# Four message-passing layers on a graph: side tiles every 14 quads instead of 16, and the preparing stage rearranged

### What does this kernel compute?

```python
edge_index = jnp.stack([src, dst])
h = jnp.maximum(_layernorm(x, axis=-1), 0.0)
# L0: weighted messages summed by src, + bias, batch norm, relu, + feature
x = x + _L0_gnn_ref(h, L0_gnn_weight, L0_gnn_bias, L0_gnn_bn_gamma, L0_gnn_bn_beta, edge_weight, src, dst)
h = jnp.maximum(_layernorm(x, axis=-1), 0.0)
# L1: hw = einsum('ni,rio->nro', h, weight); segment_sum(hw[src, rel], dst)
x = x + _L1_gnn_ref(h, L1_gnn_weight, src, dst, edge_type_8)
h = jnp.maximum(_layernorm(x, axis=-1), 0.0)
# L2: 8 heads, leaky alpha of x[src] and x[dst], softmax over each dst, sum of x[src] * alpha
x = x + _L2_gnn_ref(h, edge_index, L2_gnn_att)
h = jnp.maximum(_layernorm(x, axis=-1), 0.0)
# L3: scores = sum(Q[dst] * K[src]) * scale + (edge_attr_32 @ We + be); softmax; sum of V[src]; @ Wo + bo
x = x + _L3_gnn_ref(h, edge_index, edge_attr_32, ...)
```

### What was edited?

1. Side tiles of the attention passes: one every 14 quads instead of 16, 13 instead of 11; SyncE's 128 rows are spread over 14 quads. In the relational pass the tiles lie 56 apart instead of 60, which makes 14 instead of 13, the last one tile 760 instead of 752. Their indices are sent with one DMA per tile.
2. Preparing stage: the 29 loads of constants by ScalarE move behind the attribute rounds; the normed rows of the first two layers' norming go into `nodes` and not into the room of the records, so that GpSimd's fill of the records comes at the start; 14 of the 54 counts are taken by ScalarE, as sums of signs.
3. The bias `be` is added to the scores in four parts beside the storing of the last blocks of the relational tables, not in one piece later; `att_blk` is made later.

```diff
-SIDE_ATT = tuple(QUAD * (SIDE_FROM + SIDE_STEPS * (i + 1) + 1) + QUAD - 1 for i in range(11))
+ATT_SIDE_STEPS = 14
+SIDE_ATT = tuple(QUAD * (SIDE_FROM + ATT_SIDE_STEPS * (i + 1) + 1) + QUAD - 1 for i in range(13))
...
-SIDE = tuple(t - (QUAD if t // QUAD in DENSE else 0) for t in range(32, T_REAL - 24, 60))
+SIDE = tuple(t - (QUAD if t // QUAD in DENSE else 0) for t in range(32, T_REAL - 24, 56))
...
+ACT_COUNTS = 14
...
-        zero_rows = work[:, 2 * NB * F:2 * NB * F + max(TM_A - P_CUT * EC // P, TM_B - (E - P_CUT * EC) // P) * MSG]
+        zero_rows = arena[:, N_OH:N_OH + max(TM_A - P_CUT * EC // P, TM_B - (E - P_CUT * EC) // P) * MSG]
...
             def side_store(idx, tiles):
+                with nc.allow_non_contiguous_dma("one index of each partition, for the rows of a tile"):
+                    for i, t in enumerate(tiles):
+                        sp.dma_start(side_all[i].rearrange("(p o) -> p o", o=1), idx[:, t:t + 1]).then_inc(side_idx, 16)
...
-                        if k % 2 == 0:
-                            _, rows = nc.values_load_multi_w_load_instructions(
-                                side_rows[i:i + 1, SIDE_ROWS * k:SIDE_ROWS * (k + 2)], engines=[ENG.SP], min_val=0,
...
-                        for j in range(SIDE_ROWS):
-                            row = SIDE_ROWS * k + j
+                        for row in range(P * k // ATT_SIDE_STEPS, P * (k + 1) // ATT_SIDE_STEPS):
+                            if row % BODY == 0:
+                                _, rows = nc.values_load_multi_w_load_instructions(
+                                    side_rows[i:i + 1, row:row + BODY], engines=[ENG.SP], min_val=0,
...
             nc.gpsimd.memset(zero_rows, 0.0).then_inc(row_zero, 1)
-            pool.wait_ge(work_free, 1)
-            pool.wait_ge(h_t, NB)
+            nc.gpsimd.memset(recs[:, :, POS_ + 1:REC], 0.0).then_inc(work_zero, 1)
...
             for b in early:
                 norm(0, b)
-            load_consts()
...
+                if b == 0:
+                    act.wait_ge(rows_added, 1)
                 nc.scalar.activation(nodes[:, b, :], pout(b)[:, 0:F], ACT.Copy).then_inc(h_out, 1)
+                if b == 0:
+                    act.wait_ge(edges_in, 4 * 16)
+                if b < ACT_COUNTS:
+                    nc.scalar.activation(unused_act[:, b % 2 * EC:(b % 2 + 1) * EC], dst_i, ACT.Sign,
+                                         bias=thr_half[:, b:b + 1], scale=-1.0, accum_out=signs[:, b:b + 1])\
+                        .then_inc(some_counted, 1)
...
             biases_out(ATT_ROUNDS - 1, ATT_STEPS - 1)
+            load_consts()
...
             for b in range(NBX + 1):
-                V.tensor_scalar(unused[b % 2], key, thr[:, b:b + 1], 0.0, ALU.is_lt, ALU.add,
-                                accum_out=cum[:, 0, b:b + 1])
+                if b >= ACT_COUNTS:
+                    V.tensor_scalar(unused[1], key, thr[:, b:b + 1], 0.0, ALU.is_lt, ALU.add,
+                                    accum_out=cum[:, 0, b:b + 1])
                 V.tensor_scalar(unused[2 + b % 2], cnt, thr[:, b:b + 1], 0.0, ALU.is_lt, ALU.add,
                                 accum_out=cum[:, 1, b:b + 1])
-                if b % 2 == 1:
+                if b % 2 == 1 or b >= ACT_COUNTS:
                     drain()
+            dve.wait_ge(some_counted, ACT_COUNTS)
+            V.tensor_scalar(cum[:, 0, 0:ACT_COUNTS], signs[:], 0.5, EC / 2.0, ALU.mult, ALU.add)
...
             for b in range(made, NB):
                 block_out(1, b, rel_out)
+                i = b - made
+                if i < 4:
+                    ts = slice(i * (T // 4), (i + 1) * (T // 4))
+                    V.tensor_tensor(sc_t[:, ts, :], sc_t[:, ts, :], rep(be[:], T // 4), ALU.add)
...
-            V.tensor_tensor(sc_t, sc_t, rep(be[:], T), ALU.add)
```

More of the change, by code:

```diff
@@ L175, in gnn @@
         thr = sb("thr", [P, NKEY])
+        thr_half = sb("thr_half", [P, ACT_COUNTS])
+        signs = sb("signs", [P, ACT_COUNTS])
         head_mask = sb("head_mask", [P, HEADS])
@@ L329, in gnn @@
         unused = [hits[0], hits[1], flat_acc[:, 0:EC], flat_acc[:, 3 * T:3 * T + EC]]
+        unused_act = onehot[:, 2, :, :].rearrange("p a b -> p (a b)").bitcast(BF16)
         base_ps = psA[:, 2:4, :].rearrange("p a (b c) -> p (a b) c", c=P)
@@ L366, in gnn @@
         work_zero = sem("work_zero")
-        work_free = sem("work_free")
+        rows_added = sem("rows_added")
+        some_counted = sem("some_counted")
         iota_set = sem("iota_set")
@@ L632, in _, with side_load, side_indices @@
             msgs_p = msgs.rearrange("(p t) w -> p (t w)", t=TM)
+            side_sent = [0]
             def side_store(idx, tiles):
-                k = len(tiles)
[L637 to L644, removed]
+                with nc.allow_non_contiguous_dma("one index of each partition, for the rows of a tile"):
+                    for i, t in enumerate(tiles):
+                        sp.dma_start(side_all[i].rearrange("(p o) -> p o", o=1), idx[:, t:t + 1]).then_inc(side_idx, 16)
+                side_sent[0] += 16 * len(tiles)
+            def side_load(tiles):
+                k = len(tiles)
+                sp.wait_ge(side_idx, side_sent[0])
                 sp.dma_start(side_rows[0:k, :], side_all[0:k, :]).then_inc(side_idx, 16)
-            def side_indices(idx, tiles, n):
+                side_sent[0] += 16
+            def side_indices(idx, tiles):
                 side_store(idx, tiles)
-                side_load(tiles, n)
-                sp.wait_ge(side_idx, 32 * n + 32)
+                side_load(tiles)
+                sp.wait_ge(side_idx, side_sent[0])
             def load_turned(n, table, ring):
@@ L666, in load_turned @@
                             sp.wait_ge(tab_out[i], 16 * tab_at[m][i])
-                    i, k = divmod(q - SIDE_FROM, SIDE_STEPS)
+                    i, k = divmod(q - SIDE_FROM, ATT_SIDE_STEPS)
                     if 0 <= i < len(SIDE_ATT):
@@ L670, in load_turned @@
                             sp.wait_ge(beside_out[i % 2], 16 * (at[i % 2] + i // 2))
-                        if k % 2 == 0:
-                            _, rows = nc.values_load_multi_w_load_instructions(
-                                side_rows[i:i + 1, SIDE_ROWS * k:SIDE_ROWS * (k + 2)], engines=[ENG.SP], min_val=0,
-                                max_val=NB * P - 1,
-                                skip_runtime_bounds_check_because="the indices point to rows of the table")
-                        for j in range(SIDE_ROWS):
-                            row = SIDE_ROWS * k + j
+                        for row in range(P * k // ATT_SIDE_STEPS, P * (k + 1) // ATT_SIDE_STEPS):
+                            if row % BODY == 0:
+                                _, rows = nc.values_load_multi_w_load_instructions(
+                                    side_rows[i:i + 1, row:row + BODY], engines=[ENG.SP], min_val=0,
+                                    max_val=NB * P - 1,
+                                    skip_runtime_bounds_check_because="the indices point to rows of the table")
                             sp.dma_start(beside[row:row + 1, i % 2, 0:width],
-                                         table[bass.ds(rows[SIDE_ROWS * (k % 2) + j], 1), :]).then_inc(beside_in[i % 2], 16)
+                                         table[bass.ds(rows[row % BODY], 1), :]).then_inc(beside_in[i % 2], 16)
                     if 0 <= i - 1 < len(SIDE_ATT) and k == 0:
@@ L735, in _ @@
                 if i == 4:
-                    side_load(SIDE_L0, 0)
+                    side_load(SIDE_L0)
                 if i == 7:
-                    sp.wait_ge(side_idx, 32)
+                    sp.wait_ge(side_idx, side_sent[0])
                 if q < NQ_A:
@@ L764, in _ @@
                 load_half(h * HALF, h % RING)
-            side_indices(idx_b, SIDE, 1)
+            side_indices(idx_b, SIDE)
             for b in range(NB):
@@ L796, in _ @@
                 load_keys(k)
-            side_indices(idx_a, SIDE_ATT, 2)
+            side_indices(idx_a, SIDE_ATT)
             for i, bs in enumerate(GAT_STORES):
@@ L847, in _ @@
             nc.gpsimd.memset(zero_rows, 0.0).then_inc(row_zero, 1)
-            pool.wait_ge(work_free, 1)
-            pool.wait_ge(h_t, NB)
+            nc.gpsimd.memset(recs[:, :, POS_ + 1:REC], 0.0).then_inc(work_zero, 1)
             pool.wait_ge(tail_out, 32)
-            nc.gpsimd.memset(recs[:, :, POS_ + 1:REC], 0.0).then_inc(work_zero, 1)
             pool.wait_ge(row_zero, 2)
@@ L995, in norm @@
                         act.wait_ge(ln_rs, at_ln[n] + 1)
-                    nc.scalar.activation(H[:, b, :], X[:, b, :], ACT.Relu, bias=col[:, 6, b:b + 1],
+                    nc.scalar.activation(nodes[:, b, :], X[:, b, :], ACT.Relu, bias=col[:, 6, b:b + 1],
                                          scale=col[:, 5, b:b + 1]).then_inc(h_blk, 1)
@@ L1208, in wait_block @@
                         pe.wait_ge(h_rdy, at_rdy[n] + 1)
```

(15 more changed lines are left out.)

### What did one profiled run look like?

The page is one execution under the profiler, slowest core; times in us unless marked ns, Lnnn a source line. Parts: engine busy times, 40 slices in busy tenths (PEclk is TensorE's granted clock), DMA queues, the critical chain, the costliest instruction groups (busy, mean ns, idle before and its releaser), DMA issues. The chain is left out here.

```text
span 4473.0 us, 81819 instructions
## 1 busy us (share of the span) xinstructions
PE 3259.0 (73%) x18711; PEld 2707.3 (61%) x18711; DVE 2550.4 (57%) x6675; ACT 1506.1 (34%) x3935; POOL 3089.0 (69%) x3183
## 2 busy tenths in 40 slices
PE   5775544555956488888876888987986777777777
PEld 5765444545953356665656776876874666566665
DVE  8863333333743355455544555555556777777777
ACT  3221111110005334444443444444434444444442
POOL 1657777777723777777767777777763777777773
PEclk7577766777977699999976667567576888887888
DMA  4444367337933122222234444444433555555553
GB/s 132 184 127 137 134 120 120 135 131 248 377 126 142 50 62 62 62 60 61 62 73 109 112 110 113 112 110 114 111 92 110 161 158 164 157 163 165 159 162 89
DMA packets 288248, 567.87 MB, mean 127 GB/s; under 512 B 86169, under 2 KB 109627, under 8 KB 286590
## 3 DMA queue, kind: packets, MB, share of 16 engines
q0 software_dynamic: 114704, 268.05, 22.6%
q1 hardware_dynamic: 162708, 277.50, 19.9%
q10 hardware_dynamic: 10378, 17.13, 1.1%
HBM read 410.30 MB, written 150.02 MB: 125 GB/s over the span
## 5 line engine op out<-in xcount | busy, mean ns | idle before, releaser
L905 POOL DMA_INDIRECT msgs<-work,idx_a x797 | 766.6, 962 | 280.9 <-issue 232.1
L921 POOL DMA_INDIRECT work<-rel_table,idx_b x721 | 705.5, 979 | 357.5 <-issue 352.9
L936 POOL DMA_INDIRECT work<-kv_table,idx_a x795 | 764.1, 961 | 263.6 <-issue 259.4
L936 POOL DMA_INDIRECT work<-gat_table,idx_a x795 | 758.2, 954 | 260.3 <-issue 259.0
L1012 ACT ACTIVATE arena<-iota,dst_local 128x128 f32<-128x128 f32 x1616 | 513.9, 389 | 531.6 <-PE banks L1270 519.3
L1283 PE MATMUL banks<-work,arena 128*128 128x136 f32 x3232 | 647.6, 362 | 35.2 <-DVE work L1731 28.5
L1283 PEld LDWEIGHTS banks<-work,arena 128*128 128x128 f32 x3232 | 582.3, 261 | 104.0 <-issue 89.7
L1456 PE MATMUL banks<-nodes,work 128*128 x1616 | 320.5, 361 | 343.7 <-ACT work L1093 343.6
L1456 PEld LDWEIGHTS banks<-nodes,work 128*128 128x128 f32 x1616 | 281.9, 262 | 388.4 <-issue 388.1
L1141 ACT ACTIVATE arena<-iota,dst_local 128x128 f32<-128x128 f32 x808 | 257.4, 390 | 484.4 <-PE banks L1551 478.7
L1270 PE MATMUL banks<-nil 128*128 128x272 bf16 x1616 | 415.5, 349 | 0.0
(11 more groups left out here) (368 smaller groups left out, 5766.2 us busy)
## 6 DMA issues: line engine op xcount, KB each, us to landing
work<-msgs SPq DMA_DIRECT2D x105, 516.0 KB, 6.4
attr<-turned_all SPq DMA_DIRECT2D x204, 256.0 KB
turned_all<-work SPq DMA_DIRECT2D x202, 256.0 KB
w_rel<-turned_all SPq DMA_DIRECT2D x200, 256.0 KB
bn<-rel_table SPq DMA_DIRECT2D x1664, 0.5 KB
bn<-gat_table SPq DMA_DIRECT2D x1408, 0.5 KB
bn<-kv_table SPq DMA_DIRECT2D x1408, 1.0 KB
msgs<-bn SPq DMA_DIRECT2D x1152, 0.5 KB
```

What stands on the lines that cost most here:

```text
L905: nc.gpsimd.indirect_dma_start(msgs_all, bass.IndirectOffsetOnAxis(ap=idx_a[:, t:t + 1], axis=0), msg_ring[:, t % SPAN, :], None).then_inc ...
L921: nc.gpsimd.indirect_dma_start(row_ring[:, t % SPAN, :], None, rel_table, bass.IndirectOffsetOnAxis(ap=idx_b[:, t:t + 1], axis=0)).then_in ...
L936: nc.gpsimd.indirect_dma_start(ring[:, t % SPAN, :], None, table, bass.IndirectOffsetOnAxis(ap=idx_a[:, t:t + 1], axis=0)).then_inc(quad_d ...
```

### How fast was the old version?

| | before |
|---|---|
| time, median of 3 | 4464.51 us |
| profiled execution | 4475.0 us, span 4473.0 us |
| GpSimd busy | 3089.0 us (69%) |
| TensorE / VectorE / ScalarE busy | 3259.0 / 2550.4 / 1506.1 us |
| the chain that ended last, largest share | POOL work L936 31% |
| TensorE busy 1400 to 2330 us | 711.08 us, granted clock 0.86 |
| 54 counts on VectorE (L1826, L1828), mean | 1044 and 1042 ns |
| idle ahead of ScalarE's first turned block (L1001) | 11.76 us, in issue |
| ranks on VectorE (L1922, scan), mean | 1875 ns, 25 of them |

### What was predicted before the run?

GpSimd's one-after-another row gathers bound the gather passes, with SyncE fetching side tiles without pause in the relational pass; 4464.5 + 43 (relational) - 2 (preparing) - 2 (attention) + 1 (bias adds) = 4504.5, predicted 4505 us, range 4488 to 4520.

### What happened to the run time?

Run time went up by 0.85%.

The changed kernel takes 4503.58 us (median of 4, 4502.03 to 4506.65) against 4465.34 us for the kernel before (median of 4, 4463.62 to 4469.23): a ratio of 1.0085, 95% interval [1.0068, 1.0103], 38 us slower. Its profiled execution took 4506.65 us with a span of 4504.8 us, 31.8 us above the span of before. The profiled execution of before lay 9.7 us above its median and that of after 3.1 us above its own, which makes the difference between 38 and 32.

A forecast was written before the change was run, and what follows sets the result against it.

The forecast's parts named there:

- The main cause: Relational pass: SyncE never stops, so the fourteenth side tile costs it another 66.6 us; net +43 us.
- Where TensorE would wait: Relational pass: the last side tile, in quad 190, is stored at about 2336.6, while TensorE took that quad at about 2285.
- quad 190: Relational pass, quad of the added last side tile: it slips by about 53 us.
- the waits on gathers that go: Relational pass, behind quad 190: rows are already gathered, so waits of up to 2.9 us per quad go, about 10 us.
- The moved bias adds: Bias adds moved ahead of the relational pass: counted as a cost of +1 us.
- The preparing stage: Stage before the passes: earlier rounds, most of VectorE's saving swallowed by its next wait, constants competing; net -2 us.
- The rounds of the attributes: Preparing stage: constant issues leave the front of ScalarE's transposes, 14 Sign passes come in; rounds 3 to 4 us earlier.
- beside the constants: Preparing stage: the moved constant loads then compete with the write of the records; no separate size given.
- The attention passes: Both attention passes: two gathers fewer each, -5 us for both, counted as -2 together because of SyncE's issue time.
- SyncE's pace: Attention passes: SyncE has about 69 us of issue for 55 gathers of 69 us, so -5 us counts as -2.

### Why was the prediction right in its sum, and which of its steps missed?

**The main cause, as forecast.** A side tile is a tile of 128 rows that SyncE fetches row by row in GpSimd's place; the change has one every 56 tiles of the relational pass instead of every 60, fourteen instead of thirteen. The forecast said that SyncE issues rows without a pause there, so that a fourteenth side tile costs it another 66.6 us and the pass grows by 43 us. That is what made the kernel slower: SyncE's issue queue is full and paces the pass. The pass grew by 42.8 us in the traces (943.2 to 986.0), and the kernel by 38 us. Side tiles at 56 alone, put on the kernel before, made it 46 us slower (ratio 1.0102); spacing them at 60 again in the changed kernel took back 41 us; and leaving half of their rows out, with all fourteen tiles in place, took back 43 us. The two periods, as an estimate from the traces: GpSimd takes 1.28 us a gather; of 56 tiles one is the side tile and in the region of dense quads (quads computed by products instead of gathered) 4 in 36 are not gathered, so it needs about 56 x 32/36 - 1 = 49 gathers, 62 to 63 us, per side tile. SyncE needs 66.6 us. At 60 tiles GpSimd needs 52.3 x 1.28 = 67 us: the old spacing stood where the two engines were even. The new one took a single gather from GpSimd and gave the pass to SyncE.

**How much of the match is luck.** That 42.8 us came out against 43 is partly luck. With the rest of the change in place, fourteen side tiles instead of thirteen cost the pass 51.0 us (986.0 against 935.0), and the rest of the change had shortened a pass of thirteen by 8.2 us, which the forecast did not have. On the kernel before, the same spacing cost 39.6 us (982.8 against 943.2). In the three traces with fourteen full side tiles the pass took 982.8, 986.0 and 988.7 us, whatever GpSimd was spared.

**Where TensorE would wait: missed.** The forecast had TensorE run up to quad 190 and stand there until the last side tile is stored. TensorE took that quad at 2329.7, just after the store at 2327.3, with no wait on it. It had lost the time earlier and in parts, at the products of the dense quads: their keys, the row numbers from which VectorE makes the one-hots of these products, are loaded by the same SyncE queue, the last one 49 us later than before (2301.75 against 2252.58). VectorE waited 69.6 us for keys instead of 25.0, and TensorE's waits for VectorE's one-hots and masks rose by 69.3 us, while those for gathers fell by 41.5. When the keys were put four quads earlier in the queue, VectorE's wait fell to 3.5 us, TensorE waited 130.2 us for side tiles instead, and the kernel was no faster (ratio 1.0112 against 1.0085). The forecast saw the queue but followed only one of the two things that it carries. The size came out since both are paced by the same queue: quad 190 slipped by 46.6 us, with the pass starting 4.6 us earlier, so by 51.2 us, against 53 forecast; and from quad 190 to the next pass took 8.4 us less (53.4 against 61.8), against 10 forecast for the waits on gathers that go.

**The moved bias adds: put at +1 us, and nothing lost.** The change splits one long add of VectorE into four, ahead of the pass. In the trace of before, the single add (VectorE) and a gather (GpSimd) stand beside each other:

```profile
1547.84 6.96 DVE L2221 TENSOR_TENSOR scores<-scores,be 128x6528 f32<-128x6528 f32 x1
```

```profile
1547.62 0.94 POOL L921 DMA_INDIRECT work<-rel_table,idx_b  x1 [0.30 <-issue]
1548.86 6.75 POOL L921 DMA_INDIRECT work<-rel_table,idx_b  x1 [0.30 <-issue]
1555.92 0.99 POOL L921 DMA_INDIRECT work<-rel_table,idx_b  x1 [0.31 <-issue]
```

A gather that takes 0.94 us took 6.75 us while the add ran, in a pass that GpSimd bounds: 5.8 us. With only the side tiles at 56 and the add in its old place it happened again (an add of 6.96 us from 1552.52, a gather of 6.74 us from 1553.54). In the changed kernel the four pieces run before GpSimd's first gather, and the longest relational gather is 2.24 us. This may be most of the 8.2 us by which the pass with thirteen tiles (935.0 us) is shorter than before; no run moved the add alone. In the changed kernel itself SyncE paces the pass and no gain shows: 986.0 us, against 982.8 with the add in its old place.

**The preparing stage: right in sign and about in size, -2 forecast, -2.8 at the first scatter.** Over six traces the first scatter comes at 251.7 and 251.4 us with the old stage and at 246.2 to 250.5 with the new one. The way there was partly another one. The rounds of the attributes, forecast 3 to 4 us earlier, ended 6.0 us earlier and the records were written from 182.2 instead of 188.1. Against it, GpSimd's early fill of the records (7.4 us) held a conversion on VectorE for 8.11 us instead of 0.73, so that ScalarE's first step of the norm came 5.0 us later (22.83 against 17.80), which the forecast had not seen; and the write of the records took 21.0 us instead of 19.4 until the first read of them, beside the constants, as forecast.

**The attention passes: -2 forecast, -6.4 in the two traces** (-2.5 and -3.9). Over six traces the two passes together took 2128.1 and 2125.2 us with the old side tiles and 2120.8 to 2124.1 with the new ones, about 5 us less. That is the 5 us of the four gathers taken from GpSimd; the 3 us that the forecast took off it for SyncE's pace do not show.

**What stays open.** Read by stages, the three other parts of the change should together be worth some 15 us. With the spacing back at 60 and all the rest in place the kernel's time shows 3 us (ratio 0.9993 [0.9978, 1.0008]), and with fourteen side tiles of half the rows 5 us (0.9989 [0.9976, 1.0001]); neither is clear of zero. In the first of these traces the L0 pass, ahead of the relational one, took 1168.4 us, where the five others have 1148.2 to 1153.7; whether that is scatter or the change's doing, no run shows.

### What carries over to other kernels?

When a second engine takes work from the bounding one, write down both periods before shifting more: here 67 us of GpSimd against 66.6 us of SyncE for a side tile, and one tile in 56 instead of one in 60 cost 1% of the kernel. A queue that issues in order and shows no waits for room can be the next bound, even where nobody is yet seen waiting for it; list everything that it issues, because the engine that suffers may wait for another item (a key) than the one that was added (a row). When a change of the order moves the wait from one item of the queue to another and the time does not fall, as here (25.0 to 69.6 us on keys, then 130.2 us on side tiles), take the whole queue as full.

### What did the runs show of the hardware that was not expected?

- An elementwise add of VectorE with both inputs in SBUF (128x6528, 6.96 us) lay over one of GpSimd's indirect gathers, which took 6.75 us instead of 0.94, and 6.74 us in the run with only the side tiles at 56. The Trainium skill, SBUF — State Buffer, section "Who interferes with whom", says that a VectorE instruction with two SBUF inputs contends with a GpSimd instruction that reads SBUF; by that rule the trace agrees, if the gather's reading of its indices counts as such. The same section says that such an add was not seen to stall DMAs; here the measurement differs.
- In the other direction, a VectorE conversion of 128x128 that started at 6.62 us ended only when GpSimd's fill did. Before, that was one fill, to 7.27 us, and the conversion took 0.73 us; after, a second fill of 128x8800 followed it from 7.23 to 14.66 us, and the conversion took 8.11 us, to 14.73. Before and then after:

```profile
3.85 3.42 POOL L847 MEMSET work<- 128x3999 f32 x1
6.62 0.73 DVE L1802 CAST iota<-iota_i 128x128 f32<-128x128 int32 x1
```

```profile
3.85 3.42 POOL L855 MEMSET arena<- 128x3999 f32 x1
7.23 7.43 POOL L856 MEMSET work<- 128x8800 f32 x1
```

  The Trainium skill, SBUF — State Buffer, section "Who interferes with whom", says that where both use the shared ports, the one that issues first holds them for its whole instruction and the other blocks fully. If the conversion uses them, these rows agree in the full block and differ in the order: the second fill went ahead of a conversion that had started 0.61 us before it.
- SyncE's issue of single rows ran at 38.62/80 = 0.48 us a row including the loads of row numbers, the same before (38.59 for 80) and after.
